# A two-layer graph network on one core: the node table is made ahead of the first edges, whose rows are normalized on ScalarE

## The edit

In `begin`, on every engine, the loop over `v` is split in two: one over the 13 table units, then one over the eight groups of iteration 0. `normal_x` moves from VectorE to ScalarE, with the ReLU taken along, so that `copy_x` is a plain copy; VectorE keeps the scales and shifts (`scale_x`). SyncE loads the first two batches of `x` ahead of the first indices, and takes over nine weight loads from ScalarE; the first keys are loaded behind all stores of the table. The constants of `set_rest` are made ahead of the first statistics, ScalarE takes an early square root, and the comparisons of samples move into the loop over units.

```diff
         s_pc, s_vc, s_consts, s_wb = (sem(n) for n in ("pool_consts", "vector_memsets", "vector_consts", "base_set"))
+        s_table = sem("table_loaded")
         s_sample, s_less, s_sum, s_start, s_stored, s_starts = (sem(n) for n in (
...
 
-                load_rows(0, 0)
                 for b in range(NB):
...
                                  x[b * BT * P:hi * P, :].rearrange("(t p) f -> p t f", p=P)).then_inc(s_x[b], 16)
+                    if b == 1:
+                        load_rows(0, 0)
                 sp.wait_ge(s_vc, 1)
...
                     load_edges(0, c)
+                for to, of in ((wu_top, W_upd[0:D, :]), (wu_bot[:, :], W_upd[D:, :]), (w1_sb[:, :], W1), (w2_sb[:, :], W2)):
+                    sp.dma_start(to, of).then_inc(s_w, 16)
+                for n, of in enumerate((b_upd, beta)):
+                    sp.dma_start(bias_row[:, n, :], of.unsqueeze(0)).then_inc(s_w, 16)
+                for to, of in ((gm_sb, gamma), (b2_sb, b2), (b1_sb, b1)):
+                    sp.dma_start(to[:, :], of.partition_broadcast(P)).then_inc(s_w, 16)
                 for u in range(NU):
...
                                  y_rows[u % YB][:, 0:width_of(u), :]).then_inc(y_stored[u % YB], 16)
-                    if u == NU - 6:
+                    if u == NU - 3:
                         sp.wait_ge(s_start, 2)
                         sp.dma_start(starts_table[:, :], starts_i).then_inc(s_stored, 16)
-                    if u == NU - 5:
+                    if u == NU - 1:
                         sp.wait_ge(s_stored, 16)
...
                           .then_inc(s_starts, 16)
-                    if u >= NU - 4:
-                        if u == NU - 4:
-                            sp.wait_ge(s_starts, 16)
-                        c = u - (NU - 4)
-                        load_keys(0, 0, range(c * WINDOWS // 4, (c + 1) * WINDOWS // 4))
+                sp.wait_ge(s_starts, 16)
+                load_keys(0, 0, range(WINDOWS))
                 over_iterations(sp, emit)
...
                     dve.memset(tallies[:, :, :], 0.0).then_inc(tallied, 1)
+                    dve.memset(w2_wide[:, :], 0.0).then_inc(wide_set, 1)
+                    dve.memset(parts[0][:, :, 0:SPLIT], 0.0)
+                    dve.memset(parts[0][:, :, SPLIT:SPLIT + 1], 1.0).then_inc(s_vc, 1)
+                    set_iota()
                     statistics(0)
...
                     scale(1)
-                    set_iota()
                     statistics(2)
                     scale(2)
-                    split_samples()
                     statistics(3)
                     scale(3)
-                    compare_samples()
-                    for v in range(2 * NG + 12):
-                        if v < NU:
-                            add_row(v)
-                        if v in (1, 3, 5):
-                            statistics(4 + v // 2)
-                            scale(4 + v // 2)
-                        if v == 4:
+                    split_samples()
+                    for u in range(NU):
+                        add_row(u)
+                        if u in (1, 3, 5):
+                            statistics(4 + u // 2)
+                            scale(4 + u // 2)
+                        if u == 2:
+                            compare_highs()
+                        if u == 4:
+                            compare_lows()
+                        if u == 6:
                             set_bases()
...
                             count_covered(0)
-                        if v == 7:
+                        if u == 9:
                             set_starts()
-                        if v == NU:
-                            set_rest()
-                        if v >= NU and (v - NU) % (2 * SG) == 0 and v < NU + 2 * NG:
-                            add_sums(0, (v - NU) // (2 * SG))
-                        if v >= 7 and v % 2 == 1 and v < 7 + 2 * NG:
-                            edge_hots(0, 0, 0, (v - 7) // 2)
-                        if v >= 4 and v % 2 == 0 and v < 4 + 2 * NG:
-                            normal_x((v - 4) // 2)
-                        if v >= 2 and v % 2 == 0 and v < 2 + 2 * NG:
-                            statistics_x((v - 2) // 2)
+                        if u in (8, 10):
+                            statistics_x((u - 8) // 2)
+                        if u == 11:
+                            scale_x(0)
+                    dve.wait_ge(s_pc, 4)
+                    for n in range(NG + SG + 1):
+                        if n >= 2 * SG and n % SG == 0:
+                            add_sums(0, n // SG - 2)
+                        if n + 1 < NG:
+                            scale_x(n + 1)
+                        if n + 2 < NG:
+                            statistics_x(n + 2)
+                        if n < NG:
+                            edge_hots(0, 0, 0, n)
+                    dve.wait_ge(s_w, 16 * 9)
 
                 def statistics(b):
...
 
-                def normal_x(n):
-
+                def scale_x(n):
                     dve.wait_ge(x_rooted, n + 1)
+                    at_least(dve, x_normal, n - 1)
                     dve.reciprocal(x_scales[:, n % 2, :], x_roots[:, n % 2, :]).then_inc(x_inverse, 1)
...
                                              x_scales[:, n % 2, :], ALU.mult, ALU.mult).then_inc(x_scaled, 1)
-                    dve.wait_ge(x_scaled, n + 1)
-                    for t in range(GT):
-                        last = dve.tensor_scalar(gathered[n][:, t, :], gathered[n][:, t, :], x_scales[:, n % 2, t:t + 1],
-                                                 x_shifts[:, n % 2, t:t + 1], ALU.mult, ALU.add)
-                    last.then_inc(x_normal, 1)
 
                 def set_iota():
...
                     dve.tensor_copy(iota_b[:, :], iota_i[:, :])
+                    dve.tensor_copy(cell_key[:, :], cell_i[:, :])
+                    dve.tensor_copy(window_base[:, :, :], window_i[:, :, :])
                     dve.tensor_copy(iota[:, :], iota_i[:, :]).then_inc(s_consts, 1)
...
                 def set_bases():
...
                     dve.wait_ge(s_wb, 1)
-
-                def set_rest():
-                    dve.wait_ge(s_w, 16 * 9)
-                    dve.wait_ge(s_pc, 4)
-                    dve.tensor_copy(cell_key[:, :], cell_i[:, :])
-                    dve.tensor_copy(window_base[:, :, :], window_i[:, :, :]).then_inc(s_consts, 1)
-                    dve.memset(w2_wide[:, :], 0.0).then_inc(wide_set, 1)
-                    dve.memset(parts[0][:, :, 0:SPLIT], 0.0)
-                    dve.memset(parts[0][:, :, SPLIT:SPLIT + 1], 1.0).then_inc(s_vc, 1)
-                    dve.wait_ge(s_consts, 3)
 
                 def split_samples():
...
 
-                def compare_samples():
-                    dve.wait_ge(s_sample, 5)
+                def compare_highs():
                     dve.tensor_tensor(is_below, over(iota[0:SP_, 0:HIGHS], SAMPLES), wide(high_f, HIGHS), ALU.is_gt)\
                        .then_inc(s_less, 1)
+
+                def compare_lows():
+                    dve.wait_ge(s_sample, 5)
                     dve.tensor_tensor(is_less, over(iota[0:SP_, 0:LOWS], SAMPLES), wide(low_f, LOWS), ALU.is_gt)\
...
                     act.dma_start(wm_bot[:, :], W_msg[D:, :]).then_inc(s_wm, 16)
-                    for to, of in ((wu_top, W_upd[0:D, :]), (wu_bot[:, :], W_upd[D:, :]), (w1_sb[:, :], W1),
-                                   (w2_sb[:, :], W2)):
-                        act.dma_start(to, of).then_inc(s_w, 16)
-                    for n, of in enumerate((b_upd, beta)):
-                        act.dma_start(bias_row[:, n, :], of.unsqueeze(0)).then_inc(s_w, 16)
-                    for to, of in ((gm_sb, gamma), (b2_sb, b2), (b1_sb, b1)):
-                        act.dma_start(to[:, :], of.partition_broadcast(P)).then_inc(s_w, 16)
                     act.wait_ge(s_vc, 2)
+
+                    act.activation(u0_sb[:, 0:1], eps[:, 0:1], ACT.Sqrt).then_inc(s_table, 1)
+                    act.wait_ge(s_table, 1)
                     root(0)
                     root(1)
-                    root_of = {1: 2, 3: 3, 5: 4, 6: 5, 8: 6}
-                    for v in range(2 * NG + 12):
-                        if v in root_of:
-                            root(root_of[v])
-                        if v >= 10 and v % 2 == 0 and v < 10 + 2 * NG:
-                            copy_x((v - 10) // 2)
-                        if v < NU:
-                            normal(v)
-                        if 1 <= v <= NU:
-                            copy_turned(v - 1)
-                        if v >= 5 and v % 2 == 1 and v < 5 + 2 * NG:
-                            root_x((v - 5) // 2)
-                        if v >= 11 and v % 2 == 1 and v < 11 + 2 * NG:
-                            messages(0, (v - 11) // 2, GT)
+                    root_of = {1: 2, 3: 3, 5: 4, 7: 5, 9: 6}
+                    for u in range(NU + 1):
+                        if u in root_of:
```

(57 more changed lines are left out.)

## The program it belongs to

```python
h = maximum(layernorm(x), 0)
# layer 0
msg = relu(concat([h[src], edge_attr]) @ W_msg + b_msg)
mean_msg = segment_sum(msg, dst) / maximum(segment_sum(1, dst), 1)
u = layernorm(concat([h, mean_msg]) @ W_upd + b_upd) * gamma + beta
x = x + relu(u + h)
# layer 1: two graph convolutions with self loops, 128 -> 16 -> 128
h = maximum(layernorm(x), 0)
x = x + gcn(relu(gcn(h, W1, b1)), W2, b2)
```

## Where the time went without the edit

| | before |
|---|---|
| median of 3 runs | 2188.43 us (2182.57 to 2198.9) |
| the profiled execution: its time, its span | 2182.96 us, 2180.4 us |
| busy: TensorE, VectorE, ScalarE, GpSimd | 85%, 68%, 47%, 70% |
| chain of waits, largest shares | GpSimd 57%, issue 19%, TensorE 16% |
| mean granted TensorE clock | 0.945 |

### One profiled run, no edit

The page is one execution under the profiler, slowest core; times in us unless marked ns, Lnnn a source line. Parts: engine busy times, 40 slices in busy tenths (PEclk is TensorE's granted clock), DMA queues, the critical chain, the costliest instruction groups (busy, mean ns, idle before and its releaser), DMA issues.

```text
span 2180.4 us, 53847 instructions
## 1 busy us (share of the span) xinstructions
PE 1857.0 (85%) x16333; PEld 1421.5 (65%) x16333; DVE 1482.6 (68%) x7488; ACT 1028.8 (47%) x2348; POOL 1529.2 (70%) x1574
## 2 busy tenths in 40 slices
PE   5799888988888888888888888888888988888877
PEld 4577666666666666666666666666666666666666
DVE  7588667676666676676766767767766677767621
ACT  5366445455544454455545545545454445455300
POOL 7567777777777777777777777777777777777200
PEclk9999999999999999999999999999999999999998
DMA  7345444444444445445445445445446446445894
GB/s 197 89 122 155 120 135 131 119 135 135 119 136 139 119 137 145 117 136 150 119 136 154 118 132 164 118 136 164 117 137 168 118 136 173 119 137 157 309 364 173
DMA packets 282986, 320.86 MB, mean 147 GB/s; under 512 B 158059, under 2 KB 220693, under 8 KB 282694
## 3 DMA queue, kind: packets, MB, share of 16 engines
q1 hardware_dynamic: 224756, 211.14, 31.8%
q0 software_dynamic: 50016, 102.53, 18.0%
q10 hardware_dynamic: 7922, 3.71, 0.6%
HBM read 273.05 MB, written 44.15 MB: 145 GB/s over the span
## 4 chain that ended last, share of the span: by engine, by line
POOL 57%; issue 19%; PE 16%; DMA 3%; DVE 2%; ACT 1%; POOLq 0%; DVEq 0%; ACTq 0%
POOL work L567 57%; DMA work<-y_table,src_rows 3%; PE bank L1386 3%; PE bank L1378 2%; PE cell_banks L1395 2%; PE bank L1408 2%; PE cell_banks L1565 2%; PE bank L1565 1%; DVE cell_hot L805 1%; PE bank L1598 1%; DVE low_hot L808 1%; PE bank L1427 0%; PE bank L1501 0%; PE bank L1366 0%; PE bank L1365 0%
## 5 line engine op out<-in xcount | busy, mean ns | idle before, releaser
L567 POOL DMA_INDIRECT work<-y_table,src_rows x1531 | 1490.5, 974 | 493.6 <-issue 464.5
L805 DVE TENSOR_SCALAR cell_hot<-cell_key,cell_of 128x392 bf16<-128x392 f16 x2352 | 647.3, 329 | 9.2 <-PE cell_banks L1395 2.9
L1386 PE MATMUL bank<-work,wu_cat 128*128 128x512 f32 x766 | 450.3, 671 | 233.3 <-DMA work<-y_table,src_rows 232.3
L1228 ACT ACTIVATE cells<-cell_banks 128x784 fp8e4<-128x784 f32 x392 | 323.1, 824 | 568.1 <-PE cell_banks L1395 568.1
L1378 PEld LDWEIGHTS bank<-wm_bot,work 128*128 128x128 f32 x3126 | 445.0, 206 | 199.0 <-issue 198.9
L1395 PE MATMUL cell_banks<-cell_hot,low_hot 128*128 128x392 bf16 x2352 | 480.5, 342 | 10.8 <-DVE low_hot L808 10.6
L808 DVE TENSOR_SCALAR low_hot<-iota_b,key_low 128x128 bf16<-128x128 bf16 x2352 | 483.7, 277 | 0.0
L1378 PE MATMUL bank<-wm_bot,work 128*128 128x128 f32 x3126 | 446.9, 290 | 0.0
L1214 ACT ACTIVATE msgs<-bank 128x512 f32<-128x512 f32 x391 | 233.7, 598 | 419.3 <-PE bank L1386 396.8
L1408 PEld LDWEIGHTS bank<-hot,msgs 128*128 128x128 f32 x3126 | 403.4, 192 | 35.2 <-issue 7.2
L1408 PE MATMUL bank<-hot,msgs 128*128 128x48 f32 x3126 | 387.8, 267 | 5.4 <-DVE aggT L819 4.3
(11 more groups left out here) (246 smaller groups left out, 1190.2 us busy)
## 6 DMA issues: line engine op xcount, KB each, us to landing
work<-in_edges_T SPq DMA_DIRECT2D x195, 512.0 KB
adjacency<-cells SPq DMA_DIRECT2D x47, 784.0 KB
work<-y_table,src_rows POOLq DMA_INDIRECT x1531
keys<-in_pairs SPq DMA_DIRECT2D x784, 3.0 KB
work<-adjacency SPq DMA_DIRECT2D x15, 784.0 KB, 10.9
aggT<-adjacency SPq DMA_DIRECT2D x9, 784.0 KB, 9.5
spare<-adjacency SPq DMA_DIRECT2D x9, 784.0 KB, 9.7
hT<-adjacency SPq DMA_DIRECT2D x8, 784.0 KB, 9.3
```

The costliest lines, as they stand in the source:

```text
L567: pool.indirect_dma_start(gathered[n][:, t, :], None, table[:, :], bass.IndirectOffsetOnAxis(ap=src_rows[:, q, n * GT + t:n * GT + t + 1], ...
L805: dve.tensor_scalar(cell_hot[:, w % HB, t, :], cell_key[:, :], cell_of[:, q, w, t:t + 1], None, ALU.is_equal)
L1228: act.activation(cells[:, q, :, 2 * p:2 * p + 2, :].rearrange("p a w d -> p w a d"), pair.rearrange("p w (a d) -> p w a d", d=SUB), ACT.Co ...
L1386: pe.matmul(pm[n % 2][:, 0:c * D], ident, gathered[n][:, 0:c, :].rearrange("p t f -> p (t f)"), start=False, stop=True).then_inc(joined, 1)
```

## Expected

GpSimd's gathers of table rows were taken to set the end, which moves only with their second stop. The last group's edge products starting 10.7 us earlier gave 2188.4 - 10.7 = 2177.7; predicted 2178 us, range 2168 to 2190.

## Timing with the edit

Run time went down by 0.89%.

The changed kernel takes 2168.62 us (median of 4 executions, 2167.36 to 2175.42) against 2187.67 us before (2182.57 to 2198.9). The ratio is 0.9911, with a 95% interval of 0.989 to 0.9933: 19.5 us less (14.7 to 24.1). Timed again beside more executions of the kernel before, it came out at 0.9921 (0.9905 to 0.9936).

The account below looks back on a forecast made before the run.

Parts of the forecast that it names:

- What limits the end: GpSimd's gathers of table rows: no real wait after 117.11, so the end moves only by what GpSimd's second stop moves.
- GpSimd's second stop: GpSimd's wait ending at 117.11 us, for the first joined product of iteration 1; two stops together were put at 27.3 us.
- Where the changed kernel restarts: GpSimd after iteration 0: first edge products near 45, seven steps of 4.68 to 77.8, unchanged 28.6 us, restart near 106.4.
- Most of the earlier table turns into waiting: GpSimd, iteration 1: gathers start about 18 us earlier, near 51, and end by 91, ahead of 106.4; most gain is waited away.
- ScalarE against VectorE: Groups of iteration 0: normalization on ScalarE, about 1.65 us, fits beside TensorE's 4.68; without overlap about 7.5 a group, 2197 us.
- Loads and constants: Start of the kernel: weight loads and constants leave the path to the last group, as part of the same 10.7 us.
- 10.7 us: Iteration 0: how much earlier the last group's edge products start, 77.8 instead of 88.52; taken as the whole saving.
- 88.52 us before: Start of the last group's edge products in the kernel before, from which the forecast start of 77.8 was subtracted.

## Review

### Why the prediction was right and wrong

**The main cause.** GpSimd's stream of gathers sets the end: in the whole kernels' traces the end came 148 to 151 us behind the last gather, and the stream runs without a break once GpSimd restarts with the gathers of the third iteration. It may do so when the first edges of the second iteration are joined, which lies behind all of the first iteration's groups. Made one after another behind a finished table, those groups are through earlier, and the end moves with them. With both kernels cut off after six iterations the changed one took 329.4 us and the other 346.04 us, 16.6 us less by the medians and 17.5 by the ratios (15.5 to 19.5); in their traces the last group's edge products moved from 93.53 to 78.74 us and the restart from 124.82 to 107.62, 17.2 us. Over the whole kernel the gain was 17.3 us in one measurement and 19.5 in another (intervals from 14.0 to 24.1), so later iterations add nothing that these could show.

**What limits the end: right.** The prediction held that only GpSimd's second stop counts, the wait ahead of that restart. With fills on VectorE that made TensorE wait 6.8 us longer ahead of that point, the changed kernel's median rose by 6.8 us; the intervals leave this open by several us.

**Where the changed kernel restarts: right, by two misses that cancel.** About 106.4 us was forecast, and 106.12 was traced in an execution with TensorE at its full clock through these groups; where the clock was lower for a while, it was 110.29, and 107.62 in the cut kernel. The first group was to start near 45 us but started at 48.64, since ScalarE stood 2.11 us for moments of gathered rows just before the table's last copy, and TensorE then waited for the first normalized group. The pace was to be 4.68 us a group and was 4.31 at the end, 4.08 on the mean.

**Most of the earlier table turns into waiting: the mechanism right, the size not.** The first gather of table rows moved from 69.02 to 52.59 us, 16.4 earlier, and the stop behind that iteration's gathers grew from 7.12 to 13.66 us. So 6.5 us turned into waiting, less than half. The prediction's own figures, 18 us earlier gathers and a restart 10.7 us earlier, left 7.3 us for waiting, less than half too.

**ScalarE against VectorE: right in effect.** Normalization on ScalarE was said to fit beside TensorE's pace, and it does; but it isn't what brings most of the gain. With it back on VectorE the kernel took 2172.29 us, ratio 0.9926 (0.9907 to 0.9946), not to be told from the changed kernel's 0.9921 (0.9905 to 0.9936), and a group at the full clock took 4.32 us there too.

**Loads and constants: counted in, some 30%.** The prediction made them part of its one sum. Alone, on the kernel before, they brought 5.2 us (1.8 to 8.7) of some 17. If the parts simply add up, about 12 us, the larger part, are the order of the work; the new order alone was not run.

**The term that was mis-sized: 10.7 us, by its starting point.** The prediction took the saving from the start of the last group's edge products, 88.52 us before and 77.8 forecast, with the restart at 117.11 and 106.4. The step "88.52 us before" took the trace of one execution for the kernel's usual start, and 117.11 us for its usual restart. That execution took 2182.96 us where the median is 2187.67, and its TensorE clock happened to be full through nearly all the groups: 1.00 from 48 to 80 us, 0.97 from 80 to 96. In the trace of the cut kernel before, whose time is its median, the clock was 0.79 from 64 to 80 us and 0.50 from 96 to 112, and the restart came at 124.82. The saving measured 16.6 us with the cut kernels, 17.5 by the ratios, instead of 10.7. Against the one execution that it was read from, the forecast came out: from 117.11 to 106.12 it is 10.99 us. What was missing is time that the kernel before loses ahead of its restart in other executions and didn't lose there: 7.7 us in the trace of the cut kernel before, some 6 of them at half the clock. The sum then took this saving off the median, 2188.4, and not off the 2182.96 us of the execution that the rows came from, which would have given 2172.3, 3.6 us from the measured time. The chances and the range as such were not far off: the time came out at the low edge of the range, and 0.9% faster, within the 1% that was given 0.90 (ratio 0.9911, 0.989 to 0.9933).

**What stays open.** Where the kernel before loses time to the half clock is shown in the trace of one execution. That it does so usually rests on times and mean clocks: five of the six executions of the cut kernel before took 344.82 to 346.87 us, the traced one among them, and all six had a lower mean clock (0.856 to 0.882) than any of the cut changed one (0.884 to 0.902). The changed kernel can lose it too: the same code restarted at 106.12 us with the clock at 1.00 from 48 to 64 us and at 110.29 with 0.70 there. How the 17 us divide between the order and the clock was not separated. As an estimate, the restarts lay 11.0 us apart in the two traces with the clock nearly full and 17.2 us in the cut kernels, which leaves some 6 us, most of it for the clock. Nor is it known why the traced execution of the changed kernel was the slowest of its set both times (2175.42 and 2179.14 us); the time from its restart to its end, 2066.9 us both times, was 4 to 9 us longer than in four other traces (the kernel before and three variants).

### What to carry to other kernels

Before a saving is sized by a trace, look whether the traced execution lies near the median, and whether the clock of the stretch that the sum starts from is usual; a start whose end came at 117.11 us in one execution and at 124.82 in another can't carry a difference of 11. Take the saving off the time of the execution that the rows come from. Where timed executions and traces disagree, cut both kernels off behind the stretch in question and time that: it shows at once on which side of the cut the difference lies. And when a finished table frees an engine earlier, follow that engine to its next stop, since the end moves only with the last one.

### What the runs showed of the hardware

- TensorE's granted clock went to its lower level, 1.2 of 2.4 GHz, for different stretches in executions of nearly the same start, and stayed there while TensorE was busy without a gap: 0.50 from 64 to 80 us with 16.00 of 16.00 us busy. Ahead of it lay waits of 1.41 and 1.6 us around 46 to 48 us, which all five traces of the start with the table first have, whether the clock fell or not: its mean from 48 to 64 us was 1.00, 0.70, 0.50, 0.54 and 0.89 in them. A group of the first iteration took 8.17 us at that level and 4.32 us at the full one. The Trainium skill, page "TensorE: Matmul & The Clock Gate", section "What's actually happening", says that the gate's timing isn't reset by a kernel's start, and that one kernel shows different numbers of slow matmuls in different runs; the traces agree, with restarts at 106.12 and 110.29 us for the same code.
- A fill of 128 x 4704 bf16 was carried out as 128 x 2352 uint32 and took 2.02 us; so did the fill of 128 x 2352 bf16 at the kernel's start, whose rows aren't contiguous. In these two the time went by the elements as the instruction had them, not by bytes.
